# Two VectorE steps put behind the first merge's copy in a gated delta rule layer

## Chip, cores and metric

The kernel runs on one core of a Trainium2 chip. The metric is the device time of one execution in microseconds (us). The kernel before took 1353.95 us, the median of 3 runs (1352.48 to 1355.19).

## What is computed

One transformer layer on 1024 tokens of width 256: adaptive layer norm, a gated delta rule attention with 16 key heads and 32 value heads of 128 x 128, a gated RMS norm and an output projection, then a second norm and a feed-forward part with ternary weights. What matters here is the delta rule, cut from the reference (its chunk is 64 tokens; the kernel uses 128):

```python
M = jnp.where(slow, jnp.einsum('bhnik,bhnjk->bhnij', k_beta, k) * decay, 0.0)
Ainv = jax.scipy.linalg.solve_triangular(eye + M, jnp.broadcast_to(eye, M.shape), lower=True)
v_t = Ainv @ v_beta
k_cum = Ainv @ (k_beta * jnp.exp(g)[..., None])
...
def step(state, x):
    v_new = v_i - kc_i @ state
    out_i = q_i * jnp.exp(g_i)[..., None] @ state + attn @ v_new
    state = state * jnp.exp(g_last)[..., None, None] + jnp.einsum('bhck,bhcv->bhkv', k_dec, v_new)
```

Each chunk thus needs the inverse of a unit lower triangular matrix for each value head, and the chunks of a head follow one another through the state.

## The kernel before

The 32 value heads are worked through in 8 groups of 4. Each group has 8 chunks of 128 tokens, so that 64 chunks pass one after the other. The work is written out by hand as a software pipeline of slots. The table `SLOT` (L54) lists the steps of one slot; `steps(s)` (L59) says for slot s which steps exist and on which chunk, tile or group they work, with `c = s % 8`. Every engine runs through the same table and takes from it the steps that it has a part in, in that order. An engine executes strictly in its own order, and semaphores tie the engines together. So a step's place in `SLOT` sets what stands in front of it and behind it on each engine.

Three kinds of steps share a slot:

- `C.` steps are the recurrence of the current chunk: `ks` (TensorE: keys times state, L544; VectorE: the residual `r`, L1034), `y` (TensorE L554, ScalarE copy L759, VectorE `yd` L1041), `o` (L563, L564), `su` (state update, L571 and L1050), `og`, `ot`, `yo` (output, L586; VectorE adds it to `yacc`, L1070).
- `J.` steps prepare the next chunk. They merge the inverse of 32 x 32 diagonal blocks into that of 128 x 128: `nt` (VectorE L1088, L1090), `y4` (TensorE L517, VectorE copies `w4`, L1022 and L1023), `x4` (TensorE L525 and L527, ScalarE copies L749 to L751), `y5` (L533, L1027), `x5` (L538, L754). `z` is the gate projection (L509, ScalarE L745).
- `A.` steps prepare what comes later: a tile's projection `p0`, `p1` (L435), its convolution on VectorE `t0`, `t1`, `t2` (L958, 128 x 1024 each), and the diagonal blocks of the group after the current one.

The last of these is where the change lies. For group n the 32 x 32 diagonal blocks of all 32 (chunk, head) pairs are inverted on VectorE at once, by 31 steps of elimination (`inverse`, L1009 and L1013). They are cut into 11 pieces by `INV_CUTS`, and `INV_AT` (for group 1 `INV_FIRST`) says which piece runs in which slot, at the places `v0`, `va`, `vb` and `vc` of the table. The way to piece 0 is:

1. slot c = 1, step `dg`: VectorE writes log decays into `xtu` (L986)
2. slot c = 2, step `dexp`: ScalarE takes the exponential (L722)
3. slot c = 2, step `ntd`: VectorE multiplies `xtu` by the diagonal blocks `kkd` (L992, 128 x 1024)
4. SyncE waits for it, stores `xtu` to DRAM (`nt_scratch`, L313), waits for the store, and loads it back in another layout as `blk` (L315); behind it in SyncE's order stands a weight load (`weights`, L264)
5. slot c = 2, step `vc`: VectorE waits for `blk_loaded` and runs piece 0. Behind it on VectorE stand `msq` (L1057) and the next slot's `r` (L1034), on which TensorE's `y` waits.

```python
sp.wait_ge(ntd_ready, n)
sp.dma_start(nt_dram.rearrange("a p i -> p a i"), xtu[:, :, :]).then_inc(nt_stored, 16)
sp.wait_ge(nt_stored, n * 16)
sp.dma_start(blk[:, :, :].rearrange("p j i -> p (j i)"),
             nt_dram.rearrange("a (b j) i -> (a b) (j i)", b=NB)).then_inc(blk_loaded, 16)
```

The last piece, number 10 (14 instructions), stands at `v0` of slot c = 6. Its result `xu` is stored by SyncE (L295), and ScalarE transposes it into `xtu` (step `xt`, L727), which on ScalarE stands between the copy of `z` (L745) and the copies of `x4` (L749 to L751). SyncE then loads both back as `xc` and `xtc`, which GpSimd expands (L818) at the start of slot c = 7.

`ntd` exists in 8 slots (groups 1 to 8). In the first of them no chunk is being worked on yet; in the other seven (groups 2 to 8) the whole slot runs. The last piece of groups 2 to 8 stands in seven slots as well; group 1 has its own table.

Of the kernel before, what the change touches and what calls it, by code (L numbers as in the profile page):

```python
# [16 lines left out]
C = 128  # L17
# [29 lines left out]
NCONST = EPS_L2 + 1  # L47

INV_CUTS = (0, 4, 7, 10, 12, 14, 16, 18, 21, 24, 27, 31)
INV_AT = {2: {"vc": 0}, 3: {"va": 1, "vb": 2, "vc": 3}, 4: {"va": 4, "vb": 5, "vc": 6}, 5: {"va": 7, "vb": 8, "vc": 9}, 6: {"v0": 10}}  # L50
INV_FIRST = {3: {"va": 0, "vb": 1, "vc": 2}, 4: {"va": 3, "vb": 4, "vc": 5}, 5: {"va": 6, "vb": 7, "vc": 8}, 6: {"v0": 9, "va": 10}}
GROUP_AT = {1: ("dk", "dm", "ln", "ab", "dg"), 2: ("dexp", "ntd"), 3: ("qn",), 6: ("xt",)}

SLOT = ["J.expand", "C.ks", "J.gate", "A.p0", "A.dk", "C.og", "A.t0", "C.y", "A.dexp", "J.mask", "J.kq", "C.ot", "C.o", "J.nt", "A.ntd",  # L54
        "A.v0", "A.t1", "C.su", "A.tr0", "J.y4", "A.dm", "J.z", "A.va", "A.xt", "J.x4", "A.ln", "C.yo", "A.ab", "A.vb", "J.y5", "A.tr1", "A.t2",
        "A.qn", "A.p1", "J.x5", "A.silu", "A.dg", "A.vc", "C.rho", "C.fw"]


def steps(s):  # L59
# [3 lines left out]
    n = s // NC + 2  # L63
    for step in SLOT:
        kind, name = step.split(".")
# [11 lines left out]
        elif 1 <= n <= G:  # L77
            pieces = (INV_FIRST if n == 1 else INV_AT).get(c, {})
            if name in pieces:
# [1141 lines left out]
```

## Time and profile before

| | |
|---|---|
| median of 3 runs | 1353.95 us |
| the profiled execution, its own time | 1355.33 us |
| its span in the trace | 1353.4 us |
| TensorE matmul busy | 1193.1 us, 88% |
| VectorE busy | 987.9 us, 73% |
| ScalarE busy | 939.7 us, 69% |
| GpSimd busy | 375.4 us, 28% |
| mean granted TensorE clock | 0.96 of full speed |

Busy shares are means over the whole execution. What a moved step does is read in the slot in which it moves, from the instructions in order of time and from what each waited for. In a row of the trace the text in square brackets is the time in which the engine stood idle before the instruction, and what ended that time. Half the chain that ended last is TensorE's, a quarter VectorE's.

### The profile page before, as it was taken

How to read it: one execution, taken by the hardware profiler on the slowest of the kernel's cores; microseconds unless marked ns; L12 is line 12 of the kernel's file. 1: busy time of each engine (PE TensorE's matmuls, PEld its weight loads, DVE VectorE, ACT ScalarE, POOL GpSimd, SP SyncE). 2: the span in 40 equal slices, each digit the busy share in tenths (PEclk: the TensorE clock that was granted, in tenths of full speed). 3: DMA queues.
4: the chain of work that ended last, by engine and by line, in shares of the span. 5: the costliest groups of instructions: out<-in, count | busy, mean ns of one | idle time of the engine just before them, and what ended most of it. 6: DMA issues, size and time to landing. Idle time of an engine off the chain costs nothing.

```text
span 1353.4 us, 27336 instructions
## 1 busy us (share of the span) xinstructions
PE 1193.1 (88%) x9646; PEld 816.7 (60%) x9646; DVE 987.9 (73%) x2629; ACT 939.7 (69%) x2372; POOL 375.4 (28%) x281
## 2 busy tenths in 40 slices
PE   5766999999999999999999999999999998886587
PEld 4433666666666666676666666666666666664454
DVE  4586689667984799568966897679857994566477
ACT  3666877877777787887787778787788777453221
POOL 0002233333333133333332333332332332233100
PEclk9887999999999999999999999999999999897799
DMA  4014010401022100401040104010131004300000
GB/s 142 23 47 84 12 36 9 87 26 40 9 59 53 36 9 12 84 25 40 9 87 25 36 9 86 26 40 9 46 54 18 16 1 81 110 1 0 1 1 31
DMA packets 131110, 51.57 MB, mean 38 GB/s; under 512 B 103296, under 2 KB 123584, under 8 KB 130976
## 3 DMA queue, kind: packets, MB, share of 16 engines
q1 hardware_dynamic: 130976, 49.83, 16.0%
q8 instruction: 79, 1.29, 0.4%
q14 instruction: 55, 0.45, 0.1%
HBM read 35.99 MB, written 13.83 MB: 37 GB/s over the span
## 4 chain that ended last, share of the span: by engine, by line
PE 50%; DVE 25%; ACT 11%; issue 9%; DMA 1%; ACTq 0%; DVEq 0%; POOL 0%
PE p L586 9%; PE l L435 6%; PE gb_ps L509 5%; DVE acc L958 4%; DVE prod L1009 4%; PE p L554 4%; DVE xu L1013 4%; PE o_ps L563 3%; PE kq_ps L503 3%; PE o_ps L564 3%; PE tr L446 2%; DVE r L1034 2%; PE p L571 2%; ACT at L740 2%; PE l L533 2%
## 5 line engine op out<-in xcount | busy, mean ns | idle before, releaser
L829 POOL TENSOR_TENSOR rho<-msq,half 128x4 f32<-128x4 f32 x64 | 65.3, 1021 | 756.7 <-DVE msq L1057 756.7
L958 DVE SCALAR_TENSOR_TENSOR acc<-raw,cw,acc 128x1024 f32<-128x1024 f32 x192 | 250.8, 1307 | 6.3 <-ACT acc L679 4.1
L435 PE MATMUL l<-hT,wp 128*128 128x512 f32 x476 | 231.2, 609 | 12.3 <-ACT acc L679 8.6
L435 PEld LDWEIGHTS l<-hT,wp 128*128 128x128 f32 x476 | 87.4, 195 | 84.1 <-issue 75.9
L586 PE MATMUL p<-wo,ogT 128*128 128x256 f32 x512 | 135.8, 411 | 0.8 <-ACT ogT L769 0.8
L509 PE MATMUL gb_ps<-wz,hT 128*128 128x512 f32 x256 | 127.0, 618 | 0.0
L1070 DVE TENSOR_TENSOR yacc<-p,yacc 128x256 f32<-128x256 f32 x64 | 27.2, 425 | 130.5 <-PE p L586 129.7
L818 POOL TENSOR_TENSOR xt<-xtc,cst 128x512 f32<-128x512 f32 x64 | 121.9, 1904 | 0.0
L697 ACT ACTIVATE v<-tr,kabs 128x128 f32<-128x128 f32 x244 | 69.9, 373 | 58.7 <-PE tr L446 58.7
L825 POOL TENSOR_TENSOR qe<-kq,qe 128x512 f32<-128x512 f32 x64 | 100.2, 1566 | 22.1 <-ACT qe L735 22.1
L818 POOL TENSOR_TENSOR xm<-xc,cst 128x512 f32<-128x512 f32 x64 | 81.5, 1273 | 88.9 <-DMA xc<-x_scratch 82.0
L586 PEld LDWEIGHTS p<-wo,ogT 128*128 128x128 f32 x512 | 96.7, 199 | 15.5 <-ACT ogT L769 1.2
L1009 DVE TENSOR_TENSOR prod<-blk,xu 128x126 f32<-128x126 f32 (+35 forms) x488 | 99.9, 246 | 7.2 <-DMA blk<-nt_scratch 4.5
L1041 DVE TENSOR_TENSOR yd<-y,wdec 128x512 f32<-128x512 f32 x56 | 75.1, 1340 | 39.8 <-ACT y L759 39.8
L554 PE MATMUL p<-r,xt 128*128 128x128 f32 x448 | 66.4, 294 | 41.9 <-DVE r L1034 41.4
L554 PEld LDWEIGHTS p<-r,xt 128*128 128x128 f32 x448 | 59.1, 201 | 72.7 <-issue 72.4
L764 ACT ACTIVATE r<-o_ps 128x128 f32<-128x128 f32 x256 | 68.2, 293 | 47.6 <-PE o_ps L564 47.6
L678 ACT ACTIVATE raw<-l 128x512 f32<-128x512 f32 x119 | 70.9, 595 | 42.9 <-PE l L435 42.5
L1013 DVE TENSOR_TENSOR xu<-xu,prod 128x126 f32<-128x126 f32 (+35 forms) x488 | 100.2, 247 | 0.3
L564 PE MATMUL o_ps<-y,at 128*128 128x128 f32 x512 | 96.1, 277 | 0.4 <-ACT y L759 0.4
L563 PE MATMUL o_ps<-st,qe 128*128 128x128 f32 x448 | 89.1, 281 | 0.0
L1034 DVE SCALAR_TENSOR_TENSOR r<-p,glob,v 128x128 f32<-128x128 f32 x224 | 63.1, 344 | 33.2 <-PE p L544 31.7
(228 smaller groups left out, 2632.4 us busy)
## 6 DMA issues: line engine op xcount, KB each, us to landing
wp<-wqkvT SPq DMA_DIRECT2D x64, 128.0 KB, 2.2
wz<-wzT SPq DMA_DIRECT2D x8, 512.0 KB, 4.6
nt_scratch<-xtu SPq DMA_DIRECT2D x8, 512.0 KB, 5.0
blk<-nt_scratch SPq DMA_DIRECT2D x8, 512.0 KB, 3.2
wo<-woutT SPq DMA_DIRECT2D x8, 512.0 KB, 3.5
x_scratch<-xu SPq DMA_DIRECT2D x8, 384.0 KB, 4.9
xt_scratch<-xtu SPq DMA_DIRECT2D x8, 384.0 KB, 5.3
xc<-x_scratch SPq DMA_DIRECT2D x8, 384.0 KB, 4.7
```

Of the source, the lines that this page charges most:

```text
L435: m = pe.matmul(proj_bank(a, hf)[:, :], wp[:, kt, t, :], hT[:, kt, hf * 512:hf * 512 + 512], start=(kt == 0), stop=(kt == KT - 1))
L509: m = pe.matmul(gb_ps[:, :], hT[:, kt, tok(c)], wz[:, kt, :], start=(kt == 0), stop=(kt == KT - 1))
L554: m = pe.matmul(p0[:, h * C:(h + 1) * C], xt[:, ring, h, :], r[:, h, :] if c else v[:, par, c, h, :], start=True, stop=True)
L563: pe.matmul(o_ps[:, h * C:(h + 1) * C], qe[:, ring, h, :], st[:, c % 2, h, :], start=True, stop=False)
L564: m = pe.matmul(o_ps[:, h * C:(h + 1) * C], at[:, ring, h, :], y[:, h, :], start=(c == 0), stop=True)
L586: m = pe.matmul(p1[:, 0:D], ogT[:, h, :], wo[:, h, :], start=(h == 0), stop=(h == VG - 1))
L818: pool.tensor_tensor(dst.rearrange("p h (a b) -> p h a b", a=NB), src[:, c * VG:(c + 1) * VG, :].unsqueeze(2).broadcast_to([P, VG, NB, B]) ...
L825: pool.tensor_tensor(pairs(qe[:, ring, :, :]), q4, pairs(qe[:, ring, :, :]), ALU.mult).then_inc(qe_ready, 1)
L958: dve.scalar_tensor_tensor(out=acc[:, a % 2, :], in0=raw[:, a % 2, k:k + S], scalar=cw[:, col, k:k + 1], in1=acc[:, a % 2, :], op0=ALU.mul ...
L1009: dve.tensor_tensor(p3s[i], blk[:, j, a:b].unsqueeze(2).broadcast_to([P, b - a, j + 1]), xu[:, j, 0:j + 1].unsqueeze(1).broadcast_to([P, b ...
L1013: dve.tensor_tensor(xu[:, a:b, 0:j + 1], xu[:, a:b, 0:j + 1], p3s[i], ALU.subtract).then_inc(inv_step, 1)
L1034: m = dve.scalar_tensor_tensor(out=r[:, h, :], in0=p0[:, h * C:(h + 1) * C], scalar=glob[:, 2, c, hh:hh + 1], in1=v[:, par, c, h, :], op0= ...
```

## The change

`ntd` moves in the table from behind `J.nt` to behind `J.y4`. The last piece of the inverse moves for groups 2 to 8 from `v0` to `va`, which also stands behind `J.y4`. Nothing else is changed; group 1 keeps its places for the inverse.

```diff
-INV_AT = {2: {"vc": 0}, 3: {"va": 1, "vb": 2, "vc": 3}, 4: {"va": 4, "vb": 5, "vc": 6}, 5: {"va": 7, "vb": 8, "vc": 9}, 6: {"v0": 10}}
+INV_AT = {2: {"vc": 0}, 3: {"va": 1, "vb": 2, "vc": 3}, 4: {"va": 4, "vb": 5, "vc": 6}, 5: {"va": 7, "vb": 8, "vc": 9}, 6: {"va": 10}}
 INV_FIRST = {3: {"va": 0, "vb": 1, "vc": 2}, 4: {"va": 3, "vb": 4, "vc": 5}, 5: {"va": 6, "vb": 7, "vc": 8}, 6: {"v0": 9, "va": 10}}

-SLOT = ["J.expand", "C.ks", "J.gate", "A.p0", "A.dk", "C.og", "A.t0", "C.y", "A.dexp", "J.mask", "J.kq", "C.ot", "C.o", "J.nt", "A.ntd",
-        "A.v0", "A.t1", "C.su", "A.tr0", "J.y4", "A.dm", "J.z", "A.va", "A.xt", "J.x4", "A.ln", "C.yo", "A.ab", "A.vb", "J.y5", "A.tr1", "A.t2",
+SLOT = ["J.expand", "C.ks", "J.gate", "A.p0", "A.dk", "C.og", "A.t0", "C.y", "A.dexp", "J.mask", "J.kq", "C.ot", "C.o", "J.nt", "A.v0", "A.t1", "C.su", "A.tr0", "J.y4", "A.ntd", "A.dm", "J.z", "A.va", "A.xt", "J.x4", "A.ln", "C.yo", "A.ab", "A.vb", "J.y5", "A.tr1", "A.t2",
         "A.qn", "A.p1", "J.x5", "A.silu", "A.dg", "A.vc", "C.rho", "C.fw"]
```

Only VectorE's order changes. The table has one line less, so that every line of code stands one number lower in the changed kernel. VectorE in slot c = 2 of group 2, before (`acc` is a convolution, `st` the state, `w` the copies of the merges, `prod` the first products of piece 0):

```order
L1090 TENSOR_TENSOR at<-kq_ps,at 128x512 [waits nt_ready]
L992 TENSOR_TENSOR xtu<-blk,xtu 128x1024 [waits dexp_done]
L958 SCALAR_TENSOR_TENSOR acc<-raw,cw,acc 128x1024 [waits conv_step]
L1050 SCALAR_TENSOR_TENSOR st<-st,glob,p 128x128 [waits o_mm,su_mm]
L1050 SCALAR_TENSOR_TENSOR st<-st,glob,p 128x128 x3
L1022 TENSOR_SCALAR w<-l 32x4x32 [waits x4_mm,y4_mm]
L1023 TENSOR_SCALAR w<-l 32x4x32
L1070 TENSOR_TENSOR yacc<-p,yacc 128x256 [waits pro_zero,yo_mm]
L1027 TENSOR_SCALAR w<-l 64x256 [waits x5_mm,y5_mm]
L958 SCALAR_TENSOR_TENSOR acc<-raw,cw,acc 128x1024 [waits conv_step]
L1009 TENSOR_TENSOR prod<-blk,xu 128x16 [waits inv_step,blk_loaded,inv_init]
```

The same place in the changed kernel:

```order
L1089 TENSOR_TENSOR at<-kq_ps,at 128x512 [waits nt_ready]
L957 SCALAR_TENSOR_TENSOR acc<-raw,cw,acc 128x1024 [waits conv_step]
L1049 SCALAR_TENSOR_TENSOR st<-st,glob,p 128x128 [waits o_mm,su_mm]
L1049 SCALAR_TENSOR_TENSOR st<-st,glob,p 128x128 x3
L1021 TENSOR_SCALAR w<-l 32x4x32 [waits x4_mm,y4_mm]
L1022 TENSOR_SCALAR w<-l 32x4x32
L991 TENSOR_TENSOR xtu<-blk,xtu 128x1024 [waits dexp_done]
L1069 TENSOR_TENSOR yacc<-p,yacc 128x256 [waits pro_zero,yo_mm]
L1026 TENSOR_SCALAR w<-l 64x256 [waits x5_mm,y5_mm]
L957 SCALAR_TENSOR_TENSOR acc<-raw,cw,acc 128x1024 [waits conv_step]
L1008 TENSOR_TENSOR prod<-blk,xu 128x16 [waits inv_step,blk_loaded,inv_init]
```

The product has moved over a convolution, the state update and the two copies, and stands that much nearer to piece 0, which keeps its place.

VectorE in slot c = 6 of group 2, before, from the end of the last piece on:

```order
L1013 TENSOR_TENSOR xu<-xu,prod 128x31 [waits inv_step]
L958 SCALAR_TENSOR_TENSOR acc<-raw,cw,acc 128x1024 [waits conv_step]
L1050 SCALAR_TENSOR_TENSOR st<-st,glob,p 128x128 [waits o_mm,su_mm]
L1050 SCALAR_TENSOR_TENSOR st<-st,glob,p 128x128 x3
L1022 TENSOR_SCALAR w<-l 32x4x32 [waits x4_mm,y4_mm]
L1023 TENSOR_SCALAR w<-l 32x4x32
L1070 TENSOR_TENSOR yacc<-p,yacc 128x256 [waits pro_zero,yo_mm]
```

And in the changed kernel, from the same convolution on:

```order
L957 SCALAR_TENSOR_TENSOR acc<-raw,cw,acc 128x1024 [waits conv_step]
L1049 SCALAR_TENSOR_TENSOR st<-st,glob,p 128x128 [waits o_mm,su_mm]
L1049 SCALAR_TENSOR_TENSOR st<-st,glob,p 128x128 x3
L1021 TENSOR_SCALAR w<-l 32x4x32 [waits x4_mm,y4_mm]
L1022 TENSOR_SCALAR w<-l 32x4x32
L1008 TENSOR_TENSOR prod<-blk,xu 128x56 [waits inv_step]
L1008 TENSOR_TENSOR prod<-blk,xu 128x56
L1012 TENSOR_TENSOR xu<-xu,prod 128x2x28 [waits inv_step] x2
```

All 14 instructions of the piece now stand between the copies `w` and the addition to `yacc`.

## Rows read from the trace of the kernel before

**Rows 1.** The page: TensorE's busy time; the waits: engine, line, releaser, times.

```profile
PE 1193.1 (88%) x9646; PEld 816.7 (60%) x9646; DVE 987.9 (73%) x2629; ACT 939.7 (69%) x2372; POOL 375.4 (28%) x281
...
PE l L525 <- DVE w L1023: 30.2, 26, 2.0
```

**Rows 2.** Timeline of VectorE, slot c = 2 of group 5: start, duration, instruction.

```profile
609.21 1.22 DVE L992 TENSOR_TENSOR xtu<-blk,xtu 128x1024 f32<-128x1024 f32 x1
610.35 1.28 DVE L958 SCALAR_TENSOR_TENSOR acc<-raw,cw,acc 128x1024 f32<-128x1024 f32 x1
...
612.99 0.30 DVE L1023 TENSOR_SCALAR w<-l 32x128 f32<-32x128 f32 x1
615.84 0.42 DVE L1070 TENSOR_TENSOR yacc<-p,yacc 128x256 f32<-128x256 f32 x1 [2.56 <-PE p L586]
...
618.86 0.26 DVE L1009 TENSOR_TENSOR prod<-blk,xu 128x16 f32<-128x16 f32 x2 [0.67 <-issue]
...
620.94 1.13 DVE L1034 SCALAR_TENSOR_TENSOR r<-p,glob,v 128x128 f32<-128x128 f32 x4
```

**Rows 3.** Timeline of TensorE in the same slot and the start of the next.

```profile
613.43 0.19 PE L525 MATMUL l<-w,xt 128*32 128x32 f32 x1 [1.95 <-DVE w L1023]
...
620.44 1.88 PE L435 MATMUL l<-hT,wp 128*128 128x512 f32 x4
...
622.21 1.13 PE L554 MATMUL p<-r,xt 128*128 128x128 f32 x8
```

**Rows 4.** Timeline of SyncE: group 5, then group 1; landing times of the tile `blk`.

```profile
615.50 0.34 SPq L315 DMA_DIRECT2D blk<-nt_scratch  x1
618.75 0.37 SPq L264 DMA_DIRECT2D wp<-wqkvT  x1
...
74.11 0.34 SPq L315 DMA_DIRECT2D blk<-nt_scratch  x1
74.50 0.43 SPq L264 DMA_DIRECT2D wp<-wqkvT  x1
...
DMA to landing us min/median/max: 3.1/3.2/4.4
```

**Rows 5.** Timeline of VectorE and TensorE, slot c = 2 of group 3.

```profile
321.91 0.30 DVE L1023 TENSOR_SCALAR w<-l 32x128 f32<-32x128 f32 x1
...
328.67 0.25 DVE L1009 TENSOR_TENSOR prod<-blk,xu 128x16 f32<-128x16 f32 x2
...
332.71 1.05 PE L554 MATMUL p<-r,xt 128*128 128x128 f32 x8
```

**Rows 6.** Windows: stretch, length, busy time of each engine, granted clock, DMA share, GB/s.

```profile
322.00:327.00 5.00, 4.65 (x41) 3.42 (x42) 0.63 (x2) 0.80 (x3) 0.00 (x0) 0.66 0.64 160
```

**Rows 7.** Timeline, slot c = 6 of group 5; the last row is group 7's.

```profile
680.46 0.34 DVE L1009 TENSOR_TENSOR prod<-blk,xu 128x56 f32<-128x56 f32 x2
...
682.25 1.28 DVE L958 SCALAR_TENSOR_TENSOR acc<-raw,cw,acc 128x1024 f32<-128x1024 f32 x1
...
684.12 1.96 ACT L727 ACTIVATE xtu<-xu 128x1024 f32<-128x1024 f32 x1
...
684.89 0.30 DVE L1023 TENSOR_SCALAR w<-l 32x128 f32<-32x128 f32 x1
...
686.66 0.27 ACT L751 ACTIVATE xt<-l 32x128 f32<-32x128 f32 x1
...
687.64 0.68 PE L533 MATMUL l<-xm,nt 128*64 128x64 f32 x8
...
973.97 2.82 PE L586 MATMUL p<-wo,ogT 128*128 128x256 f32 x8
```

**Rows 8.** Timeline of TensorE in the last group, two slots.

```profile
1170.31 2.04 PE L554 MATMUL p<-r,xt 128*128 128x128 f32 x8 [4.17 <-DVE r L1034]
...
1177.52 1.03 PE L571 MATMUL p<-yd,ktok 128*128 128x256 f32 x4
...
1205.25 1.13 PE L554 MATMUL p<-r,xt 128*128 128x128 f32 x8 [1.09 <-DVE r L1034]
...
1209.52 1.03 PE L571 MATMUL p<-yd,ktok 128*128 128x256 f32 x4
```

## The prediction

> **What bounds the kernel now.** I began with the page, where TensorE is busy for 88% of the span [rows 1], and then read the waits. The wait that the change aims at is there: TensorE's first `x4` matmul waited 30.2 us in 26 slots for VectorE's copy `w4` [rows 1]. After that I read the timeline of the two kinds of slots in which an instruction moves. In slot c = 2, TensorE stands for 1.95 us in front of `x4` [rows 3], while on VectorE the product of 1.22 us and a convolution run ahead of the copies [rows 2]. The other six slots c = 2 of groups 2 to 8 show 1.93 to 1.95 us, the seven slots c = 6 show 1.91 or 1.92 us. Between the `x4` and the next `y` TensorE runs its matmuls one behind the other, so what starts them later makes the slot longer. SyncE decides the rest: it carries the product to DRAM and back before piece 0 may start, and piece 0 stands on VectorE ahead of `r`, for which `y` waits.
>
> **The product, slot c = 2, seven slots.** *What is gained.* Without the product in front, the convolution starts at 609.21 in place of 610.35 [rows 2]; the state update and the copies follow it 1.14 us earlier. That is less than the 1.95 us of idle time, so `x4` and all that TensorE does behind it come 1.14 us earlier.
>
> *What is lost.* The product now starts when the copies are done, at 612.99 + 0.30 - 1.14 = 612.15 [rows 2]. It fits into VectorE's idle 2.56 us in front of `yacc`, so it costs VectorE nothing. But from the product's start to the first product of piece 0 it is 618.86 - 609.21 = 9.65 us [rows 2]: 1.25 us to the store, 5.0 us to the load, 3.4 us to the landing and the start. This path has no slack: VectorE already stood for 0.67 us ahead of piece 0, with nothing but the load to wait for [rows 2]. Piece 0 now starts at 612.15 + 9.65 = 621.80, 2.94 us later than at 618.86. Behind it wait `msq`, `r` and `og`, and for `r` TensorE's `y`, which followed piece 0's start by 622.21 - 618.86 = 3.35 us [rows 2, 3]. TensorE's projection in front of `y` [rows 3], being 1.14 us early, ends at 620.44 + 1.88 - 1.14 = 621.18; then TensorE stands for 4.0 us. Groups 2 and 6 have the times of group 5.
>
> In groups 3, 4, 7 and 8 TensorE ran slowly behind the idle 1.94 us: the granted clock was 0.66 on the mean of the 5 us there, so part of them at the lower level of 1.2 GHz [rows 6], and from the copy to `y` it took 10.80 us against 9.22 in group 5, 1.58 us more [rows 2, 3, 5]. There piece 0 comes at 321.91 - 1.14 + 0.30 + 9.65 = 330.72 against 328.67, and `y` 3.35 us later at 334.07 against 332.71: 1.36 us later. Sum: 3 x 2.94 + 4 x 1.36 = 14.3 us.
>
> *The load gets company.* In group 5 the weight load behind `blk` was issued 3.25 us after it, when `blk` had landed, since it waited for its projection [rows 4]. That projection is now 1.14 us earlier and the load of `blk` 2.94 us later, so the weight load follows at once. This pair is seen once before, in group 1, 0.39 us apart, and there `blk` took 4.4 us to land, against 3.1 or 3.2 [rows 4]. Bounds: 0 and 1.2 us. I take 1.15, as it is the same pair of transfers. Six slots (group 8 has no weights left): 6.9 us.
>
> *The clock.* TensorE's wait in front of `y` grows to some 4 or 5 us in each of seven slots. The nearest row is in the last group: behind a wait of 4.17 us, `y` took 2.04 us instead of 1.13, and from `y` to the state update it was 7.21 us against 4.27, 2.94 us more [rows 8]. At the other end stands the fall behind 1.94 us, which cost 1.58. Bounds: 0 and 2.94 each; I take the middle of 1.58 and 2.94, 2.25. Seven slots: 15.8 us.
>
> For bounds on the path itself I also weighed a rule. The store and the start behind it took 5.0 us of the path. The Trainium skill (DMA: Bandwidth & Descriptors, "Anatomy of one DMA") gives about 2.0 us plus the bytes over 436 GB/s for one DMA of the GpSimd path; for 512 KB this is an estimate of 3.2 us, and with it in place of 5.0 the sum would be some 12 us smaller. The trace agrees for the load and not for the store.
>
> **The last piece, slot c = 6, seven slots.** The 14 instructions take 682.25 - 680.46 = 1.79 us [rows 7], so that `x4` comes 1.79 us earlier; TensorE's idle 1.91 us allow that. But ScalarE's transposition `xt` waits for the piece and stands in front of the copies of `x4`. It began at 684.12, right behind the copy of `z` [rows 7]. Now the piece ends at 684.89 + 0.30 - 1.79 + 1.79 = 685.19, so `xt` begins at 685.25, 1.13 us later, and the last copy ends at 686.93 + 1.13 = 688.06 in place of 686.93 [rows 7]. `y5`, which started at 687.64 behind `yo` [rows 7], needs that copy and starts at 688.1: 0.5 us later, and the 1.79 us are gone. Seven slots: 3.5 us. TensorE's idle time moves from `x4` to `y5` and grows to 2.2 us. It was followed by a slow `yo` of 2.82 us in one of seven slots, group 7 [rows 7]. I take three to four, 2.5 more, at 1.58 us: 4.0 us (bounds -1.6 and 9.5).
>
> **At nothing.** SyncE stores the inverse 3 us later and loads it back a good 1 us later; GpSimd expands it within the next slot and TensorE needs it half a slot on. In group 1's slot no chunk is worked on: the convolution fills VectorE's 4.8 us of waiting for the exponential, and the product starts as before. If that cover failed, it would cost 1.3 us once.
>
> **Sum.** 14.3 + 6.9 + 15.8 + 3.5 + 4.0 = 44.5 us more. The profiled execution took 1355.3 us, which gives 1399.8; it lies 1.4 us above the median of the runs, so against the median it is 1398 us.
>
> **The rivals.**
> - *The load is not slowed.* For it speaks that the weight load is issued later and that one row alone shows the pair. Then 6.9 us fall away: 1391 us. By the Trainium skill (DMA: Bandwidth & Descriptors, "Queues, rings and completion order") each DMA engine consumes descriptors in ring order, by which a later load on the same queue waits behind the earlier one. The 4.4 us of group 1 speak against it.
> - *The clock holds, or the slow matmuls are hidden.* 14.3 + 6.9 + 3.5 and no fall in slot c = 6 (-1.6) make 23 us: 1377 us. Without the slowed load it is 1370. The four slow slots behind only 1.94 us speak against it.
> - *The delay spreads.* VectorE's late inverse pieces or the late reload also make `r` late in slots 3 to 7. Each 1 us in the seven groups adds 7 us: 1405 to 1420. VectorE's busy share of 73% speaks against it.
> - *Faster.* What stands behind piece 0 is not late, since the way to DRAM and back hides. TensorE keeps 7 x 1.14 us, and the four slow stretches of 1.58 us in slot c = 2 vanish: 14.3 us, 1340 us. It decides at the path from the product to piece 0: `r` is early if it takes 618.86 - 1.14 - 612.15 = 5.6 us or less, in time up to 6.7 us. It takes 9.65.
> - *No change.* The gain of `x4` and the later `y` cancel, as they would if that path took some 6 us. The orders of the engines show that the change does move the instructions, so that it does nothing is no rival.
>
> **How the numbers follow.** Forecast as summed 0.50 (1381 to 1409, with the clock terms at their ends); load not slowed 0.22 (1391); clock holds 0.10; delay spreads 0.10; faster 0.05; no change 0.03. The predicted time is the forecast's, 1398 us. The range is 1376 to 1409: it takes in the forecast's bounds, the rival of the load and the upper part of the clock's, and leaves out some 2 in 10. About 0.2%, 2.7 us, is what a measurement can tell here from no change. Faster 0.05, same 0.03, slower 0.92.
>
> **What would show it.** Right: in slots c = 2 of groups 2 to 8 `x4` waits 0.8 us in place of 1.95; the first product of piece 0 has 3.6 to 5 us idle in front of it, ended by the load of `blk`; `y` waits 4 to 5 us for `r`; the clock falls behind it; the landing of `blk` has a median of 4.4 us; in slots c = 6 `xt` waits for L1012 and `y5` for the copy L750. Wrong: if `r` starts no later against `x4` than before, the central step is false; if `y` waits but takes 1.13 us, the clock term is; if `blk` lands in 3.2 us, the load term is.

## The result and the profile after

The changed kernel takes 1391.95 us (median of 4 runs), against 1353.22 us before (4 runs, 1344.17 to 1355.19): the ratio is 1.029, with a 95% interval of 1.023 to 1.036. One of the four executions of the changed kernel, 1953.22 us at a mean clock of 0.558, was disturbed: it counts in that median but not in the ratio, and the other three took 1389.18, 1389.50 and 1394.41 us. The profiled execution took 1389.5 us with a span of 1387.6 us, 34.2 us more than before.

First the page's line of busy times, then the waits (engine, line, releaser, us in total, times, longest). VectorE does the same work as before, to 2.4 us. What has grown is waiting.

```profile
PE 1200.2 (86%) x9577; PEld 826.1 (60%) x9646; DVE 985.5 (71%) x2629; ACT 941.1 (68%) x2372; POOL 377.6 (27%) x281
```

```profile
PE p L553 <- DVE r L1033: 72.3, 36, 6.6
...
DVE prod L1008 <- issue: 34.4, 7, 5.3
...
PE l L532 <- ACT xt L750: 17.2, 9, 2.3
...
PE l L524 <- DVE w L1022: 7.4, 15, 0.8
```

The same two waits for `r` and for the copies `xt` before:

```profile
PE p L554 <- DVE r L1034: 41.4, 29, 6.4
PE l L533 <- ACT xt L751: 1.9, 2, 0.9
```

All line numbers are one lower than before. The wait that the change removes fell from 30.2 us to 7.4 us [rows 1]. Three others grew. `y` (L553) waits 72.3 us for `r`, against 41.4 us before. The first product of piece 0 (L1008) has 34.4 us of idle time in front of it in seven slots. `y5` (L532) now waits 17.2 us for ScalarE's copies, against 1.9 us.

**Slot c = 2.** Below is the timeline of VectorE, then of TensorE, in group 5 (start, duration, instruction, and in brackets the idle time ahead and what ended it).

```profile
625.65 0.30 DVE L1022 TENSOR_SCALAR w<-l 32x128 f32<-32x128 f32 x1
625.98 1.22 DVE L991 TENSOR_TENSOR xtu<-blk,xtu 128x1024 f32<-128x1024 f32 x1
...
629.57 1.28 DVE L957 SCALAR_TENSOR_TENSOR acc<-raw,cw,acc 128x1024 f32<-128x1024 f32 x1
635.75 0.26 DVE L1008 TENSOR_TENSOR prod<-blk,xu 128x16 f32<-128x16 f32 x2 [4.89 <-issue]
...
637.82 1.13 DVE L1033 SCALAR_TENSOR_TENSOR r<-p,glob,v 128x128 f32<-128x128 f32 x4
```

```profile
626.09 0.19 PE L524 MATMUL l<-w,xt 128*32 128x32 f32 x1 [0.81 <-DVE w L1022]
...
633.10 1.88 PE L434 MATMUL l<-hT,wp 128*128 128x512 f32 x4
639.09 1.13 PE L553 MATMUL p<-r,xt 128*128 128x128 f32 x8 [4.11 <-DVE r L1033]
...
640.32 1.91 PE L502 MATMUL kq_ps<-kq 128*128 128x256 f32 x4
...
645.02 1.03 PE L570 MATMUL p<-yd,ktok 128*128 128x256 f32 x4
```

The product starts when the copy is done, 0.33 us behind the copy's start. `x4` waits 0.81 us in place of 1.95 [rows 3]. From the product to piece 0 it is 635.75 - 625.98 = 9.77 us, against 9.65 before [rows 2]; VectorE has nothing to do for the last 4.89 us of it. The trace names no releaser there ("issue"), but the load of `blk`, issued at 632.26 (below), landed 3.4 us later, at 635.66, just ahead of piece 0. `r` stands behind piece 0, and `y` behind `r`. From `x4` to `y` it is now 13.00 us, where it was 8.78 [rows 3]. Over the seven slots this distance sums to 91.5 us against 67.8, and 7 x 1.14 = 8.0 us come off for the earlier `x4`: `y` is 15.7 us later in sum.

Behind the wait the matmuls are slow: `kq_ps` takes 1.91 us, where it took 1.03, and from `y` to the state update it is 5.93 us, where it was 4.39. These are the rows of before, TensorE in group 5, and after them the window of the changed kernel behind `y`; the seventh figure of the window is the granted clock.

```profile
622.21 1.13 PE L554 MATMUL p<-r,xt 128*128 128x128 f32 x8
623.39 1.03 PE L503 MATMUL kq_ps<-kq 128*128 128x256 f32 x4
626.60 1.03 PE L571 MATMUL p<-yd,ktok 128*128 128x256 f32 x4
```

```profile
639.00:644.00 5.00, 4.91 (x24) 4.39 (x25) 4.97 (x8) 2.32 (x6) 5.00 (x3) 0.66 0.00 0
```

A mean of 0.66 says that part of these 5 us ran at the lower level of 1.2 GHz. Over the seven slots, `y` to the state update sums to 42.2 us against 31.0: 11.2 us more.

**The load.** First SyncE's timeline in group 5, then the landing times from the view of the tile `blk`:

```profile
632.26 0.34 SPq L314 DMA_DIRECT2D blk<-nt_scratch  x1
632.65 0.43 SPq L263 DMA_DIRECT2D wp<-wqkvT  x1
```

```profile
DMA to landing us min/median/max: 3.2/3.4/3.9
```

The weight load follows at 0.39 us, as forecast. It slows `blk` very little: the median landing is 3.4 us, against 3.2 [rows 4].

**Slot c = 6**, group 5: ScalarE, then TensorE.

```profile
703.68 1.96 ACT L726 ACTIVATE xtu<-xu 128x1024 f32<-128x1024 f32 x1 [1.12 <-DVE xu L1012]
...
706.22 0.27 ACT L750 ACTIVATE xt<-l 32x128 f32<-32x128 f32 x1
```

```profile
701.87 0.19 PE L524 MATMUL l<-w,xt 128*32 128x32 f32 x1
...
706.54 0.68 PE L532 MATMUL l<-xm,nt 128*64 128x64 f32 x8 [2.29 <-ACT xt L750]
...
709.46 0.68 PE L537 MATMUL l<-xt,w 128*64 128x64 f32 x8
...
712.97 1.05 PE L553 MATMUL p<-r,xt 128*128 128x128 f32 x8
```

`x4` has no wait any more, but `xt` waits 1.12 us for the last piece, and `y5` waits 2.29 us for the copies behind `xt`. From the copy `w4` to `y5` it was 687.64 - 684.89 = 2.75 us [rows 7]; now it is 706.54 - 701.43 = 5.11 us. That is 2.36 us more, of which the shift gives back 1.79: `y5` is 0.57 us later. From `y5` to `y` it is 6.43 us here, but 8.05 to 8.11 us in groups 2, 3, 4, 6 and 7, where the matmuls behind the idle time ran slowly. Before, a slow stretch stood in one of these slots (group 7), behind `x4`. The seven slots cost 10.1 us: 2.5 from `x4` to `y5` and 7.6 from `y5` to `y`.

Sum: 15.7 + 11.2 + 10.1 = 37.0 us. In group 8's slot c = 6 a slow stretch behind the slot's own `y` makes `x4` another 1.5 us late, which is not in this sum; group 2's slot began 1.5 us earlier than before. The 34.2 us of the spans leave 2.8 us of gain that I did not trace to a cause. Outside the places counted here the two executions differ as well: the distance from one `y` to the next by up to 1.3 us either way, and what stands behind the last `y` by 2.7 us.

### The profile page after: what moved, and what is told of

It is laid out like the page before. It is cut to its first block, busy times and chain, and to the rows that moved or that the text cites. A ratio compares the mean times of both kernels' runs of the same rounds, so it can differ in the third digit from the quotient of the medians.

```text
span 1387.6 us, 27267 instructions
## 1 busy us (share of the span) xinstructions
PE 1200.2 (86%) x9577; PEld 826.1 (60%) x9646; DVE 985.5 (71%) x2629; ACT 941.1 (68%) x2372; POOL 377.6 (27%) x281
## 3 DMA queue, kind: packets, MB, share of 16 engines
q1 hardware_dynamic: 130976, 49.83, 15.8%
## 4 chain that ended last, share of the span: by engine, by line
PE 47%; DVE 25%; issue 12%; ACT 10%; DMA 2%; ACTq 0%; DVEq 0%; POOL 0%
PE p L585 6%; PE gb_ps L508 6%; PE l L434 5%; DVE prod L1008 4%; PE p L553 4%; DVE xu L1012 4%; DVE acc L957 4%; PE kq_ps L502 3%; PE o_ps L562 3%; PE o_ps L563 3%; DVE r L1033 3%; PE p L570 2%; DMA nt_scratch<-xtu 2%; PE tr L445 2%; PE tr L578 2%
## 5 line engine op out<-in xcount | busy, mean ns | idle before, releaser
L434 PE MATMUL l<-hT,wp 128*128 128x512 f32 x476 | 237.6, 624 | 17.6 <-ACT acc L678 11.5
L957 DVE SCALAR_TENSOR_TENSOR acc<-raw,cw,acc 128x1024 f32<-128x1024 f32 x192 | 246.9, 1286 | 7.4 <-ACT acc L678 5.1
L553 PE MATMUL p<-r,xt 128*128 128x128 f32 x448 | 70.8, 307 | 72.4 <-DVE r L1033 72.3
L585 PE MATMUL p<-wo,ogT 128*128 128x256 f32 x512 | 129.0, 395 | 0.8 <-ACT ogT L768 0.8
L1008 DVE TENSOR_TENSOR prod<-blk,xu 128x126 f32<-128x126 f32 (+35 forms) x488 | 100.4, 248 | 39.5 <-issue 34.4
L817 POOL TENSOR_TENSOR xt<-xtc,cst 128x512 f32<-128x512 f32 x64 | 125.8, 1965 | 0.0
L553 PEld LDWEIGHTS p<-r,xt 128*128 128x128 f32 x448 | 62.2, 211 | 103.0 <-issue 102.7
L585 PEld LDWEIGHTS p<-wo,ogT 128*128 128x128 f32 x512 | 93.1, 192 | 13.9 <-ACT ogT L768 1.0
```

What stands on the lines that cost most here:

```text
L434: m = pe.matmul(proj_bank(a, hf)[:, :], wp[:, kt, t, :], hT[:, kt, hf * 512:hf * 512 + 512], start=(kt == 0), stop=(kt == KT - 1))
L553: m = pe.matmul(p0[:, h * C:(h + 1) * C], xt[:, ring, h, :], r[:, h, :] if c else v[:, par, c, h, :], start=True, stop=True)
L585: m = pe.matmul(p1[:, 0:D], ogT[:, h, :], wo[:, h, :], start=(h == 0), stop=(h == VG - 1))
L817: pool.tensor_tensor(dst.rearrange("p h (a b) -> p h a b", a=NB), src[:, c * VG:(c + 1) * VG, :].unsqueeze(2).broadcast_to([P, VG, NB, B]) ...
L957: dve.scalar_tensor_tensor(out=acc[:, a % 2, :], in0=raw[:, a % 2, k:k + S], scalar=cw[:, col, k:k + 1], in1=acc[:, a % 2, :], op0=ALU.mul ...
L1008: dve.tensor_tensor(p3s[i], blk[:, j, a:b].unsqueeze(2).broadcast_to([P, b - a, j + 1]), xu[:, j, 0:j + 1].unsqueeze(1).broadcast_to([P, b ...
```

## The experiments

The theory: the product's way to DRAM and back holds piece 0, `r` is queued behind piece 0, and TensorE's clock falls in the wait so made; beside it, in slot c = 6, ScalarE's `xt` holds the copies of `x4`. The rivals were that the product's lateness spreads by other ways, that the load is slowed, and that the loss is mostly the last piece's. Each ratio is to runs of the kernel before on the same chip.

**1. The product alone.** The last piece goes back to `v0`.

```diff
-... 6: {"va": 10}}
+... 6: {"v0": 10}}
```

> Only the product is moved, the last piece stays in front. Theory (its way to DRAM and back gates the residual r): in the seven slots c = 2 piece 0 waits 4.8 to 5 us, y waits 4.0 to 4.7 us for r and the clock falls behind it, as in the full change; the slots c = 6 are as before, y5 at 2.3 us behind x4. Time: 27 us over the kernel before (15.7 from y, 11.3 from the clock), some 1379. Rival (the last piece in front of ScalarE's transposition carries the loss): under 10 us over the kernel before.

Measured: 1394.07 us, ratio 1.031 (1.026 to 1.035). The product alone carries the whole loss, 15 us more than expected. From `x4` to `y` in slots c = 2 the sum is 91.5 us, the same as with the full change. The excess is the clock's, in two places. From `y` to the state update the sum is 47.6 us, 16.6 over before, where the full change's profile had 11.2. And in the slots c = 6, where the order is that of before, `x4` had the idle time of before (1.91 us) in groups 2 to 7, and the matmuls behind it were slow in all six; before, it was one of seven. At 1.55 us each the five more cost 7.8 us. (In group 8 `x4` waited 0.24 us only.) Group 5, TensorE, and the window there, with the granted clock at 0.66; then the same eight matmuls and the window before, at 1.00:

```profile
705.15 0.19 PE L524 MATMUL l<-w,xt 128*32 128x32 f32 x1 [1.91 <-DVE w L1022]
705.53 2.94 PE L585 MATMUL p<-wo,ogT 128*128 128x256 f32 x8
708.40 1.12 PE L532 MATMUL l<-xm,nt 128*64 128x64 f32 x8
...
705.00:710.00 5.00, 4.85 (x43) 3.73 (x44) 0.85 (x3) 1.69 (x4) 0.00 (x0) 0.66 0.56 86
```

```profile
685.72 1.99 PE L586 MATMUL p<-wo,ogT 128*128 128x256 f32 x8
...
685.00:690.00 5.00, 4.67 (x47) 3.42 (x48) 2.23 (x4) 2.94 (x8) 0.00 (x0) 1.00 0.51 82
```

So 1.9 us of idle time can be followed by a fall or not.

**2. The last piece alone**, in the kernel before.

```diff
-... 6: {"v0": 10}}
+... 6: {"va": 10}}
```

> Only the last piece is moved, the product stays in front. Theory: in slots c = 6 x4 starts 1.8 us earlier, the transposition waits 1.1 us for the piece, y5 starts 4.7 us behind x4 (2.3 before), and in five or six of seven slots the clock falls behind the wait of 2.3 us; slots c = 2 as before. Time: 8 to 10 us over the kernel before, some 1362. Rival (the piece fits into idle time and costs nothing): 0 to 12 us under the kernel before.

Measured: 1356.5 us, ratio 1.003 (1.001 to 1.006): by the ratio 4.6 us over before, less than expected. The mechanism is the expected one in all seven slots (`xt` waits 1.1 us, `y5` 2.3 us), but a slow stretch follows in one of seven only. Group 5, TensorE:

```profile
689.75 0.68 PE L533 MATMUL l<-xm,nt 128*64 128x64 f32 x8 [2.28 <-ACT xt L751]
692.66 0.68 PE L538 MATMUL l<-xt,w 128*64 128x64 f32 x8
696.17 1.05 PE L554 MATMUL p<-r,xt 128*128 128x128 f32 x8
```

Here `y` follows `y5` by 6.42 us, as before. The order of the steps costs a steady 0.57 us per slot; the falls come on top, and how many there are is not fixed by this slot's order.

**3. Fillers in the wait.** The full change, with four matmuls ahead of `y`'s wait for `r`. Their result is overwritten. The trace records each of these matmuls as two.

```diff
+ if c == 3 and g < G:
+     pe.wait_ge(yo_taken, u - 1)
+     for _ in range(4):
+         pe.matmul(p1[:, :], ident, hT[:, 0, 0:512], start=True, stop=True)
  pe.wait_ge(r_ready, g * 7 + c)
```

> The full change, and in the seven slots in which y waits for r TensorE runs 4 filler matmuls of 512 columns (3.5 us) in front of that wait. Theory (the slow matmuls behind the wait come from TensorE's idle time): r and y start where they do in the full change, y takes 1.1 us and from y to the state update it is 4.4 us instead of 5.8 to 6.9; time 10 to 11 us under the full change, some 1381. Rival (they are slow for another reason, for instance what VectorE and ScalarE do at the same time): from y to the state update stays at 5.8 us or more, and the time at 1391.

Measured: 1371.68 us, ratio 1.016 (1.011 to 1.020). By the ratios this is 1.3% or some 19 us less than the full change, where 10 to 11 were expected; the two intervals are wide enough for some 7 to 30 us. TensorE, group 5, with the fillers at L554, and the window behind `y`:

```profile
630.31 3.60 PE L554 MATMUL p<-hT,cst 128*128 128x512 f32 x8
634.42 1.16 PE L557 MATMUL p<-r,xt 128*128 128x128 f32 x8 [0.52 <-DVE r L1037]
...
635.63 1.03 PE L502 MATMUL kq_ps<-kq 128*128 128x256 f32 x4
...
638.72 1.03 PE L574 MATMUL p<-yd,ktok 128*128 128x256 f32 x4
...
634.00:639.00 5.00, 4.58 (x35) 4.36 (x36) 4.97 (x10) 2.29 (x7) 5.00 (x4) 1.00 0.00 0
```

From `x4` to `y` it is 12.70 to 13.70 us: nothing is earlier, since the wait is the product's. But from `y` to the state update it is 4.29 or 4.30 us in all seven slots, 30.1 us in sum, against 42.2 with the full change. The granted clock behind `y` is 1.00 here and was 0.66 with the full change. Nothing but TensorE's idle time and clock was changed in these slots, and that is worth 12 us against the profile of the full change and 17.5 against that of experiment 1. Another 3.4 us of the gain lie in the slots c = 6, which have no fillers: three of them have a slow stretch behind `y5`, not five.

**4. `xt` behind the copies.** The full change, with ScalarE's `xt` behind `x4` in the table.

```diff
-... "A.va", "A.xt", "J.x4", "A.ln", ...
+... "A.va", "J.x4", "A.xt", "A.ln", ...
```

> The full change with ScalarE's transposition xt behind the copies of x4 instead of in front of them. Theory (the last piece's gain is lost since the transposition that waits for it stands in front of these copies): in slots c = 6 y5 starts behind yo, 2.3 us behind x4, no clock fall there, so that each of seven slots is 2.4 us shorter than in the full change and five or six falls of 1.65 us go: 25 us under the full change, some 1366. Rival (the copies are late anyway, or the later stores and reloads make the expansion on GpSimd late): 0 to 8 us under the full change.

Measured: 1372.28 us, ratio 1.016 (1.012 to 1.019), again 1.3% or some 19 us less than the full change and 6 over what I expected. Slot c = 6 has become free of waits on this path: `x4` to `y5` takes 2.30 or 2.31 us and `y5` to `y` 6.42, with no slow stretch. That gives back the 10.1 us of the change and 14 us more, since `x4` keeps its 1.79 us and the one slow stretch of before is gone. Slot c = 2 is as bad as in experiment 1: `y` to the state update sums to 47.4 us, 5.2 more than in the profile of the full change, so that the two profiles differ by 17 us and not by 24.

**5. The same without the product's move.** The kernel before, with the last piece at `va` and `xt` behind `x4`.

```diff
-... 6: {"v0": 10}}
+... 6: {"va": 10}}
-... "A.va", "A.xt", "J.x4", "A.ln", ...
+... "A.va", "J.x4", "A.xt", "A.ln", ...
```

> The kernel before (product in front), with the last piece at va as in the change and ScalarE's transposition behind the copies of x4. Theory: y5 stays 2.3 us behind x4, which comes 1.8 us earlier in seven slots, and no clock fall follows there: 12.5 us under the kernel before, up to 5 us more or less by clock falls in slots c = 2 that depend on chance, some 1338. Rival (something later, as the reload of the inverse, takes the gain back): within 4 us of the kernel before.

Measured: 1339.89 us, ratio 0.992 (0.989 to 0.995), as expected. One half of the change is thus a gain once the waiter on ScalarE is out of the way of the copies. Experiments 4 and 5 differ in the product alone, and by the ratios by 2.3% of the time before, some 32 us.

**6. Piece 0 later.** Experiment 4, with piece 0 behind `og` of the next slot, thus behind `r`. The product stays where the change put it.

```diff
-INV_AT = {2: {"vc": 0}, 3: {"va": 1, ...
+INV_AT = {3: {"ve": 0, "va": 1, ...
-... "C.og", "A.t0", ...
+... "C.og", "A.ve", "A.t0", ...
```

> The full change with the transposition behind x4's copies, and with piece 0 of groups 2 to 8 moved from the end of slot c = 2 to behind og in slot c = 3, so that r and og stand in front of VectorE's wait for blk. Theory (the loss is r queued behind that wait, not the late product as such): y waits for r no more (under 0.5 us in seven slots), the clock does not fall there, and the slots c = 2 and 3 together take within 1 us of what they take before; time 1333 to 1348. Rival (the late inverse makes other things late): above 1360.

Measured: 1341.45 us, ratio 0.992 (0.990 to 0.995): 31 us less than experiment 4. VectorE, then TensorE, group 5:

```profile
604.97 1.22 DVE L991 TENSOR_TENSOR xtu<-blk,xtu 128x1024 f32<-128x1024 f32 x1
...
612.08 1.13 DVE L1033 SCALAR_TENSOR_TENSOR r<-p,glob,v 128x128 f32<-128x128 f32 x4 [2.16 <-PE p L543]
613.12 1.12 DVE L1063 SCALAR_TENSOR_TENSOR og<-o_ps,rho,zt 128x128 f32<-128x128 f32 x4
614.75 1.34 DVE L1008 TENSOR_TENSOR prod<-blk,xu 128x16 f32<-128x16 f32 x2 [0.51 <-issue]
```

```profile
613.81 1.05 PE L553 MATMUL p<-r,xt 128*128 128x128 f32 x8
...
619.70 1.10 PE L570 MATMUL p<-yd,ktok 128*128 128x256 f32 x4 [1.28 <-DVE yd L1040]
```

The product is as late as with the change, and piece 0 starts 9.78 us behind it, as there. But `r` runs while the load is under way; it waits for TensorE's `ks` and no longer for the inverse. `y` has no wait in any of the seven slots and follows `x4` by 8.73 us. This is the run that decides: what costs is that `r` is queued behind the wait for the load, and not the lateness of the product as such. It rules out that the delay spreads by another way. Something is paid still: piece 0 now stands ahead of `yd`, so that from `y` to the state update it is 5.6 to 6.0 us, 41.2 in sum against 31.0. With the product in front and piece 0 in the same place (experiment 9) this sum is 37.4, so that some 4 us of it are the late product's and the rest is the place of piece 0.

**7. The convolution behind, the product in front.** Experiment 5, with `t1` behind `y4` in every slot.

```diff
-... "A.v0", "A.t1", "C.su", "A.tr0", "J.y4", "A.dm", ...
+... "A.v0", "C.su", "A.tr0", "J.y4", "A.t1", "A.dm", ...
```

> As e5, and the convolution t1 moved behind the copies w4 in every slot; the product stays in front of the state update. Theory (what holds x4 is the work in front of w4, and the convolution has nobody waiting for it at once): in slots c = 2 x4 waits 0.75 us instead of 1.95 and in slots c = 6 not at all, piece 0 starts no later than before: 8 us under e5, and no falls: some 1325 to 1332. Rival (VectorE's order in the ordinary slots makes w5, r or the tile's silu late): not under e5.

Measured: 1330.96 us, ratio 0.985 (0.982 to 0.988). This takes 1.2 us from in front of the copies as the change does, but moves an instruction that issues no transfer and for which nobody waits soon. VectorE, then TensorE, group 5:

```profile
596.28 1.22 DVE L992 TENSOR_TENSOR xtu<-blk,xtu 128x1024 f32<-128x1024 f32 x1
...
598.86 0.30 DVE L1023 TENSOR_SCALAR w<-l 32x128 f32<-32x128 f32 x1
599.18 1.28 DVE L958 SCALAR_TENSOR_TENSOR acc<-raw,cw,acc 128x1024 f32<-128x1024 f32 x1
...
605.81 0.26 DVE L1009 TENSOR_TENSOR prod<-blk,xu 128x16 f32<-128x16 f32 x2 [1.74 <-issue]
```

```profile
609.15 1.13 PE L554 MATMUL p<-r,xt 128*128 128x128 f32 x8 [0.96 <-DVE r L1034]
```

`x4` waits 0.75 us, and no slot c = 2 or c = 6 has a slow stretch behind `x4` or `y5`. The product's path still shows: 9.53 us to piece 0, and `y` waits 0.94 to 1.52 us.

**8. A smaller dose.** The kernel before, with the product only behind the convolution, so that it is 1.3 us late and `x4` gains nothing.

```diff
-... "J.nt", "A.ntd", "A.v0", "A.t1", "C.su", ...
+... "J.nt", "A.v0", "A.t1", "A.ntd", "C.su", ...
```

> The kernel before, with the product moved over one convolution only (t1), so that it starts 1.2 us later and x4 gains nothing. Theory (dose): from the product to piece 0 it is 9.5 to 9.9 us, piece 0 starts 1.2 us later in the slots whose VectorE had to wait for the load and up to 0.5 us later where a clock fall had made room, y moves by the same: 4 to 9 us over the kernel before, plus up to 5 us of clock falls. Rival (only moving it behind w4 matters): within 2 us of the kernel before.

Measured: 1359.57 us, ratio 1.007 (1.004 to 1.009), by the ratio 9 us over before, within what was expected (4 to 9, and up to 5 for the clock). Where no slow stretch covers it, piece 0 has 1.70 to 2.17 us of idle time ahead and `y` comes 9.82 to 10.51 us behind `x4`, 1.0 to 1.7 later than in group 5 before. In the two slots that have a slow stretch behind `x4`, `y` is not later at all. So the path has no slack, and it passes on the 1.3 us that it is given. It does not make the whole loss: of the 8.3 us between the two profiles the distance from `x4` to `y` has 3.5 in sum, and 2.7 lie in the slots c = 6, which have the order of before.

**9. Everything together.** Experiment 7 with piece 0 behind `og`.

```diff
-INV_AT = {2: {"vc": 0}, 3: {"va": 1, ...
+INV_AT = {3: {"ve": 0, "va": 1, ...
-... "C.og", "A.t0", ...
+... "C.og", "A.ve", "A.t0", ...
```

> The order of the run with the convolution behind w4 (product in front, last piece at va, transposition behind x4's copies), and piece 0 moved behind og in slot c = 3. Theory: y waits no more for r (there 0.9 to 1.5 us in seven slots), but the state update's matmuls wait some 1 us for yd, which piece 0 now delays: 0 to 5 us under that run, 1326 to 1331. Rival (VectorE's order there is already what bounds): same time or over it.

Measured: 1330.34 us, ratio 0.985 (0.982 to 0.987). This cannot be told from experiment 7: the measurement fits the expected gain of 0 to 5 us and its rival alike. These two are the best versions: 1.5% under the kernel before and 4.3% under the change.

**10. Fillers in the old wait.** The kernel before, with two matmuls of 448 columns ahead of `x4`'s wait in the slots c = 2 and c = 6.

```diff
+ if c in (3, 7) and u < SLOTS:
+     pe.wait_ge(proj_taken, min(2 * (u + CT + 1) + 1, 2 * LAST + 2))
+     for _ in range(2):
+         pe.matmul(l2[:, 0:448], ident, hT[:, 0, 0:448], start=True, stop=True)
  pe.wait_ge(w4_ready, u + 1)
```

> The kernel before, with two filler matmuls of 448 columns (1.7 us) on TensorE in front of its wait of 1.9 us for w4, in the seven slots c = 2 and seven c = 6. Theory (the clock falls behind an idle time of 1.9 us in a share of the slots): no slow stretch in these 14 slots, all slots c = 2 take 8.8 us from x4 to y, 5 falls of 1.6 us less than in the profiled execution before: 5 to 8 us under the kernel before, and less spread between its runs. Rival (clock falls are given back by the slack behind them): within 2 us of the kernel before.

Measured: 1343.95 us, ratio 0.994 (0.992 to 0.996), 7.8 us less with work added. TensorE, group 5, and the window there:

```profile
605.37 1.67 PE L525 MATMUL l<-hT,cst 128*128 128x448 f32 x4
607.38 0.22 PE L529 MATMUL l<-w,xt 128*32 128x32 f32 x1 [0.35 <-DVE w L1027]
```

```profile
607.00:612.00 5.00, 4.65 (x48) 3.39 (x48) 2.30 (x5) 1.82 (x11) 0.00 (x0) 1.00 0.64 154
```

The granted clock is 1.00, and none of the fourteen slots has a slow stretch behind `x4`. Before, five had one, at 1.55 to 1.6 us: 5 x 1.58 = 7.9 us, about the gain of the medians. The two profiled executions differ by more, 12.7 us, since other slots differ as well, so that the close match is in part luck.

## Why the prediction came out as it did

The result, 1391.95 us, lies in the range of 1376 to 1409 and 6 us under the 1398 forecast. It is the time of the first rival, that the load is not slowed (1391), and that rival's mechanism is what the trace shows. That the number fits so closely is in part luck: in the profile the clock term behind `y` is 4.6 us smaller than forecast, the slots c = 6 cost 2.6 us more, and 2.8 us of gain are untraced.

- *`x4` 1.14 us earlier in slots c = 2.* Right: it waits 0.79 to 0.81 us in all seven.
- *Piece 0 held by the product's path of 9.65 us; `y` 14.3 us later in sum.* Right. Over the seven slots the path took 9.67 to 10.14 us, the idle time ahead of piece 0 was 4.8 to 5.3 us, `y` waited 4.0 to 4.7 us, and the sum is 15.7 us, with the load's share in it. Experiment 6 shows that the queue behind piece 0 is the cause, and experiment 8 shows the same path with a smaller dose.
- *The load of `blk` slowed by 1.15 us in six slots, 6.9 us.* This step failed. The weight load does follow at 0.39 us, but the landing has a median of 3.4 us. What is left of the term is at most 15.7 - 14.3 = 1.4 us. I took one row, group 1's 4.4 us [rows 4], for the price of the pair. In the changed kernel the same pair, 0.39 us apart, landed `blk` in 3.3 to 3.5 us in groups 2 to 7, and in 3.9 us in group 1, so the 4.4 us were not the price of the pair. Group 1's load is the slow one in other profiles too (4.2 us in experiment 1, 4.4 in experiment 3, with 3.4 in group 2 of both). What slows that load was not tried. The Trainium skill (DMA: Bandwidth & Descriptors, "Queues, rings and completion order") says that each DMA engine consumes its descriptors in ring order; by that a load issued later on the same queue leaves the earlier one alone. The 3.4 us agree with it but for 0.2 us.
- *The clock behind `y`, 7 x 2.25 = 15.8 us.* Right in its mechanism; the size differs from one profile to the next. It was 11.2 us in that of the changed kernel, 16.6 and 16.4 in those of experiments 1 and 4, all within the bounds. Experiment 3 took it away whole: 12 us in its profile. The sign that the prediction named for it was too narrow: in group 5 `y` waited and took 1.13 us, and the slow matmuls came just behind it (`kq_ps`, 1.91 us).
- *Slot c = 6: `y5` 0.5 us later, 3.5 us in sum.* Right: 0.57 us in six slots. In group 8 the slow stretch ahead of `x4` covers it: counted from `x4` the seven slots have 3.3 us without it, and 1.5 more with it.
- *The clock in slot c = 6, three to four falls, 4.0 us.* Under-estimated against the profile, with five falls and 6.8 us net (10.1 - 3.3), and over-estimated against experiment 2 with its one fall. Its bounds held both. That the last piece is the cause of the falls cannot be said: experiment 1, which leaves it in front, had six.
- *Startup at nothing.* The slots before group 2's were 1.5 us faster, in experiment 1 too, and not in experiment 4. I have no cause for it.
- *The other rivals.* That the clock holds fell with every profile of the change. That the delay spreads fell with experiment 6. That the kernel becomes faster hung on a path of 5.6 us or less, and the path is 9.7.

What stays open: why equal slots with equal idle time are followed by a slow stretch in one kernel and not in another. The spread of the kernel before itself, from 1344 to 1357 us over all its runs, would fit a number of falls that changes by execution, but only the profiled executions show the slots, so this is argued and not shown.

## What to carry to other kernels

A step that is moved takes with it everything that it issues: here 1.2 us on VectorE drew a round trip to DRAM of 8.4 us behind it, and what stood behind the wait at its far end was the instruction that the next chunk needed. Before moving a step, follow it to that wait and read what is queued behind it on the same engine; then either move the waiter behind the urgent instruction (experiments 4 and 6; in 6 the next instruction in the queue then paid a part) or move a step for which nobody waits (experiment 7). Where an idle time of TensorE can't be removed, price the slow matmuls behind it as well as the wait, and try fillers, which gave 0.6% in the kernel before and 1.3% in the changed one.

## What the hardware showed that I had not expected

- Slots c = 6 with the same order of instructions and the same idle time ahead of `x4`, 1.91 us, were followed by slow matmuls in one of seven (before) and in all six that had it (experiment 1). A slow stretch cost 1.55 us from `x4` to `y`.
- Filler matmuls of 1.67 us, which leave 0.31 to 0.36 us idle, removed these stretches in all fourteen slots. The longer fillers of experiment 3 did so behind `y` in all seven, though up to 1.38 us stayed idle.
- A store of 512 KB to DRAM and the start of the load behind it take 5.0 us (group 5), the load back 3.2 us (median), with a second load 0.39 us behind it 3.4 us.
